# First edge layer of a two-layer graph network: places of 128 edges in place of 256

## The edit

Layer 0 gets places of 128 edges: 832 of them, each with one gather, one matmul call without accumulation and one add. Four places (a quad, 512 positions) are now one turn of the pipeline: 208 quads replace 220 pairs. VectorE adds four banks per turn where it added two. The banks 0 to 3 are used by every quad, and the matmul of a place waits for the add of the same bank in the quad before. The semaphores `summed[0]` and `added[0]` count places. Layer 1 keeps its pairs; the window tables of both layers get 7 columns of 128 in place of 4. Some buffers are shared to make room for the longer tables.

```diff
-SW = 2 * P
-W = (EN + NB * (SW - 1)) // SW
-W = -(-W // 20) * 20
-Q = -(-W // P)
+SW = P, 2 * P
+NW = [(EN + NB * (w - 1)) // w for w in SW]
+NW = [-(-NW[0] // 8) * 8, -(-NW[1] // 20) * 20]
+W = NW[1]
+Q = -(-NW[0] // P)
...
+QUADS = NW[0] // 4
...
-                at_least(pool, summed[0], q - TSLOTS + 1)
+                at_least(pool, summed[0], (q - TSLOTS + 1) * 4)
...
-            def add0(q, s, w, block):
-                if w == 0:
-                    dve.wait_ge(summed[0], q + 1)
-                    at_least(dve, added[0], q)
-                else:
-                    dve.wait_ge(added_first[0], q + 1)
+            def add0(q, w, block):
+                dve.wait_ge(summed[0], q * 4 + w + 1)
+                at_least(dve, added[0], q * 4 + w)
                 a = acc[:, ds(block * A0, A0)]
-                v.tensor_tensor(a, a, ps[:, 2 * (s % 2) + w, :], ALU.add).then_inc((added_first, added)[w][0], 1)
+                v.tensor_tensor(a, a, ps[:, w, :], ALU.add).then_inc(added[0], 1)
...
-                    v10 = blocks_of(q - 1, HALF)
-                    numbers0[:] = [v10[2 * k:2 * k + 2] for k in range(HALF)]
+                    n = min(HALF, QUADS - q + 1) if isinstance(q, int) else HALF
+                    v20 = blocks_of((q - 1) * 4, 4 * n)
+                    numbers0[0:n] = [v20[4 * k:4 * k + 4] for k in range(n)]
...
                 if behind:
-                    for w in range(2):
-                        add0(q - 1, s - 1, w, numbers0[t5][w])
+                    for w in range(4):
+                        add0(q - 1, w, numbers0[t5][w])
...
-                for w in range(2):
-                    last = a.activation(keyp[:, t5, 2 * w:2 * w + 2], rw0[:, s, 2 * w:2 * w + 2, 1:2].rearrange("p c o -> p (c o)"),
-                                        ACT.Identity, bias=base[:, ds(q * 2 + w, 1)])
+                for w in range(4):
+                    last = a.activation(keyp[:, t5, w:w + 1], rw0[:, s, w, 1:2], ACT.Identity, bias=base0[:, ds(q * 4 + w, 1)])
...
-                at_least(pe, added[0], q - 1)
-                for w in range(2):
-                    for cc in range(2):
-                        last = t.matmul(ps[:, 2 * (s % 2) + w, :], oh[:, s % 2, 2 * w + cc, :], xu[:, t5, 2 * w + cc, 3 * V:XU],
-                                        start=(cc == 0), stop=(cc == 1))
-                last.then_inc(summed[0], 1)
+                for w in range(4):
+                    at_least(pe, added[0], q * 4 + w - 3)
+                    t.matmul(ps[:, w, :], oh[:, s % 2, w, :], xu[:, t5, w, 3 * V:XU], start=True, stop=True).then_inc(summed[0], 1)
```

More of the change, by code:

```diff
@@ L42 @@
 PAIRS = W // 2
+QUADS = NW[0] // 4
 PTURNS = PAIRS // PSLOTS
+QTURNS = -(-QUADS // PSLOTS)
+QLAST = QUADS - (QTURNS - 1) * PSLOTS
 HALF = PSLOTS // 2
@@ L46 @@
 DUM = 20
-FILLS = W * SW // (P * DUM)
-assert FILLS * P * DUM == W * SW and HALF == TSLOTS
+ROWS = QTURNS * PSLOTS * 4 * P, W * SW[1]
+FILLS = [r // (P * DUM) for r in ROWS]
+assert all(f * P * DUM == r for f, r in zip(FILLS, ROWS)) and HALF == TSLOTS < QLAST <= PSLOTS
 assert PTURNS * PSLOTS == PAIRS and PSLOTS % TSLOTS == 0 and PSLOTS % 2 == 0
@@ L93, in program @@
         posD = [nc.dram_tensor(f"pos{l}", [P, EC], i32).ap() for l in range(2)]
-        eD = [nc.dram_tensor(f"sorted{l}", [W * SW, r], i32).ap() for l, r in ((0, R0), (1, R1))]
+        eD = [nc.dram_tensor(f"sorted{l}", [ROWS[l], r], i32).ap() for l, r in ((0, R0), (1, R1))]
         tabD = [nc.dram_tensor(f"windows{l}", [1, Q * P], i32).ap() for l in range(2)]
@@ L105, in program @@
         cst = sb("cst", [P, CW])
-        base = sb("base", [P, W])
+        both = sb("both", [P, W + 2 * 4 * RZ])
+        base, base0 = both[:, 0:W], both[:, 0:NW[0]]
+        assert NW[0] <= W + 2 * 4 * RZ
         rw0 = sb("rw0", [P, PSLOTS, 4, R0], i32)
-        rwz = sb("rwz", [P, 2, 4, RZ])
+        rwz = both[:, W:W + 2 * 4 * RZ].rearrange("p (s c r) -> p s c r", s=2, c=4)
         srec = sb("srec", [P, 2, CH * R1], i32)
         spos = sb("spos", [P, 2, CH], i32)
-        keyp = sb("keyp", [P, TSLOTS, 4])
-        tab = sb("tab", [P, LEAD + W], i32)
+        tab = sb("tab", [P, LEAD + NW[0]], i32)
         ps = ctx.enter_context(nc.psum_tensor("ps", [P, 8, 512], f32))
@@ L121, in program @@
         ident, tri, ones, iota = (cst[:, c:c + P] for c in (C_ID, C_TRI, C_ONE, C_IOTA))
+        keyp = tri[:, 0:TSLOTS * 4].rearrange("p (s c) -> p s c", s=TSLOTS)
         at = [0]
@@ L229, in program @@
         arep = ps[:, 2, 3 * P:4 * P]
-        rwf = rwz.rearrange("p s c r -> p (s c r)")
+        rwf = both[:, W:W + 2 * 4 * RZ]
         hT, hb = rwf[:, 0:2 * P], rwf[:, 2 * P:2 * P + F]
@@ L256, in loop, with pair_turns @@
             return eng.Fori(n0, n1)
-        def pair_turns(eng, one):
+        def pair_turns(eng, one, turns=PTURNS, last=PSLOTS):
             for s in range(PSLOTS):
                 one(0, s)
-            with loop(eng, 1, PTURNS - 1) as it:
+            with loop(eng, 1, turns - 1) as it:
                 for s in range(PSLOTS):
                     one(it, s)
-            for s in range(PSLOTS):
-                one(PTURNS - 1, s)
+            for s in range(last):
+                one(turns - 1, s)
         def at_least(eng, sem, value):
@@ L294, in fill @@
             eng.dma_start(eD[l].rearrange("(p n m) r -> p n (m r)", p=P, m=DUM),
-                          dummy[l].rearrange("p (o f) -> p o f", o=1).to_broadcast((P, FILLS, DUM * r))).then_inc(filled[l], 16)
+                          dummy[l].rearrange("p (o f) -> p o f", o=1).to_broadcast((P, FILLS[l], DUM * r))).then_inc(filled[l], 16)
         def send(sp, part):
@@ L317, in load_tables @@
             if l == 1:
-                sp.wait_ge(added[0], PAIRS)
+                sp.wait_ge(added[0], NW[0])
+            n = NW[l]
             sp.dma_start(tab[0:1, 0:LEAD], tabD[l][0:1, 0:LEAD]).then_inc(tab_in, 16)
-            sp.dma_start(tab[0:1, LEAD:LEAD + W], tabD[l][0:1, 0:W]).then_inc(tab_in, 16)
-            sp.dma_start(base[:, :], baseD[l][0:1, 0:W].to_broadcast((P, W))).then_inc(tab_in, 16)
+            sp.dma_start(tab[0:1, LEAD:LEAD + n], tabD[l][0:1, 0:n]).then_inc(tab_in, 16)
+            sp.dma_start((base0, base)[l], baseD[l][0:1, 0:n].to_broadcast((P, n))).then_inc(tab_in, 16)
             for h in range(2):
@@ L326, in records @@
         def records(sp, l, rw, used):
+            n, each, turns = ((4, 4, QTURNS), (2, 1, PTURNS))[l]
             def one(it, h):
-                at_least(sp, used, it * PSLOTS + (h - 1) * HALF)
-                sp.dma_start(rw[:, h * HALF:(h + 1) * HALF, :, :].rearrange("p s (w c) r -> p (s w) (c r)", w=2),
-                             eD[l][ds((it * 2 + h) * (HALF * 2 * SW), HALF * 2 * SW), :].rearrange("(q p c) r -> p q (c r)", p=P, c=2)
+                at_least(sp, used, (it * PSLOTS + (h - 1) * HALF) * each)
+                sp.dma_start(rw[:, h * HALF:(h + 1) * HALF, :, :].rearrange("p s (w c) r -> p (s w) (c r)", w=n),
+                             eD[l][ds((it * 2 + h) * (HALF * 4 * P), HALF * 4 * P), :].rearrange("(q p c) r -> p q (c r)", p=P, c=4 // n)
                              ).then_inc(rec_in[l][h], 16)
@@ L335, in records @@
                 one(0, h)
-            with loop(sp, 1, PTURNS) as it:
+            with loop(sp, 1, turns) as it:
                 for h in range(2):
@@ L383, in _ @@
             records(sp, 0, rw0, summed[0])
-            sp.wait_ge(summed[0], PAIRS)
+            sp.wait_ge(summed[0], NW[0])
             sp.dma_start(room[:, 0:S * S // 2 + V * S // 2], wbig).then_inc(wbig_in, 16)
@@ L474, in _ @@
             pool.wait_ge(h_stored, 48)
-            pair_turns(pool, gather0)
+            pair_turns(pool, gather0, QTURNS, QLAST)
             pool.wait_ge(filled[1], 16)
@@ L534, in ranks @@
                 c.link(v.tensor_copy(tot, ps[:, 0, 64:64 + NBE]))
-                c.link(v.tensor_scalar(nwin, tot, float(SW - 1), None, ALU.add))
+                c.link(v.tensor_scalar(nwin, tot, float(SW[l] - 1), None, ALU.add))
                 c.link(v.tensor_copy(nwi.bitcast(i32), nwin))
-                c.link(v.tensor_scalar(nwi.bitcast(i32), nwi.bitcast(i32), SW.bit_length() - 1, None, ALU.arith_shift_right))
+                c.link(v.tensor_scalar(nwi.bitcast(i32), nwi.bitcast(i32), SW[l].bit_length() - 1, None, ALU.arith_shift_right))
                 c.link(v.tensor_copy(nwin, nwi.bitcast(i32)))
@@ L540, in ranks @@
                 c.link(v.tensor_tensor(exc, wend, nwin, ALU.subtract))
-                c.link(v.tensor_scalar(exc, exc, float(SW), -1.0, ALU.mult, ALU.add))
+                c.link(v.tensor_scalar(exc, exc, float(SW[l]), -1.0, ALU.mult, ALU.add))
                 c.link(v.tensor_tensor(off, exc, ps[:, 0, 0:NBE], ALU.add))
@@ L633, in blocks_of @@
                 _, numbers = nc.values_load_multi_w_load_instructions(
-                    tab[0:1, ds(pair * 2 + LEAD, 2 * n)], engines=(mybir.EngineType.DVE,), min_val=0, max_val=NB - 1,
```

(47 more changed lines are left out.)

## The program it belongs to

```python
h = maximum(layernorm(x), 0)
# layer 0, one row per edge: xj = h[dst], r = edge_attr_4[:, :3], dist = edge_attr_4[:, 3:4]
m0, m1 = tensor_product(xj, (dist, r))        # four products of scalars and vectors
agg = segment_sum(merge(m0 + lin0(xj), m1 + lin1(xj)), src, num_segments=6250)
x = x + h + tensor_product(h, agg) + lin(h)
# layer 1, one row per edge: xj = h[src]; gated messages are summed by dst
h = maximum(layernorm(x), 0)
x = x + linear(h + segment_sum(sigmoid(edge_attr_16 @ W.T + b) * message(h[src], edge_attr_4), dst))
```

## The kernel as it stood

| what | value |
|---|---|
| time, median of 3 runs | 5808.98 us (5805.12 to 5809.37) |
| profiled execution, its own time | 5769.65 us |
| profiled execution, span | 5768.0 us |
| busy over the span: PE, DVE, ACT, POOL | 3109.8, 3035.5, 1464.8, 3369.6 us |
| gathers of layer 0 (880): busy, idle before them | 832.0, 469.8 us |
| gathers of layer 1 (880): busy, idle before them | 838.2, 748.0 us |
| granted TensorE clock, share of full speed, 1300 to 2300 us | 0.84 to 0.87 |

### Profiler output for the unedited kernel

How to read it: one execution, slowest core, us unless ns; L and a number is a source line. 1 busy time by engine, 2 the same in 40 slices (tenths; PEclk the granted TensorE clock), 3 DMA queues, 4 the chain that set the end, 5 groups by cost and what they waited for, 6 DMA issues and landing times.

```text
span 5768.0 us, 59972 instructions
## 1 busy us (share of the span) xinstructions
PE 3109.8 (54%) x15986; PEld 1917.2 (33%) x15986; DVE 3035.5 (53%) x4974; ACT 1464.8 (25%) x4824; POOL 3369.6 (58%) x3420
## 2 busy tenths in 40 slices
PE   0000000036676676747777667777846565565667
PEld 0000000012222222324554445455634444444445
DVE  7744381034454544535565555555755665565663
ACT  1000000023333333312221112121234444444443
POOL 2577777756666666645555555555255555555552
PEclk9999999988888888867887778877978888888888
DMA  5001000123333333443333223323344444444444
GB/s 179 6 7 41 9 9 10 28 64 93 92 94 93 93 95 92 90 63 87 88 94 82 81 80 83 85 80 86 99 114 115 119 115 113 120 120 119 119 112 75
DMA packets 556283, 481.88 MB, mean 84 GB/s; under 512 B 224454, under 2 KB 475592, under 8 KB 555848
## 3 DMA queue, kind: packets, MB, share of 16 engines
q0 software_dynamic: 153760, 303.39, 21.6%
q1 hardware_dynamic: 362664, 142.20, 9.3%
q10 hardware_dynamic: 39808, 35.70, 2.0%
HBM read 425.27 MB, written 55.72 MB: 83 GB/s over the span
## 4 chain that ended last, share of the span: by engine, by line
PE 29%; another core or an unknown queue 24%; issue 17%; POOL 13%; DVE 9%; ACT 5%; DVEq 1%; ACTq 1%; DMA 0%; SPq 0%; POOLq 0%
POOL sorted L423 13%; PE ps L1386 6%; PE ps L1186 5%; PE ps L1252 3%; PE ps L1136 3%; ACT acc L1093 3%; PE ps L1366 2%; DVE room L764 2%; PE ps L1281 2%; DVE acc L645 1%; PE ps L1243 1%; DVE room L628 1%; PE ps L1207 1%; PE ps L1293 1%
## 5 line engine op out<-in xcount | busy, mean ns | idle before, releaser
L423 POOL DMA_INDIRECT sorted<-srec,spos x1564 | 1646.5, 1053 | 1071.3 <-issue 458.3
L444 POOL DMA_INDIRECT acc<-t_rows,acc x880 | 838.2, 952 | 748.0 <-DVE acc L829 325.8
L1186 PE MATMUL ps<-room 128*128 128x512 f32 x1760 | 905.8, 676 | 597.7 <-DVE room L628 373.0
L444 POOL DMA_INDIRECT room<-h_rows,rw x880 | 832.0, 945 | 469.8 <-issue 264.8
L1386 PE MATMUL ps<-ws,acc 128*128 128x448 f32 x880 | 481.9, 679 | 580.2 <-ACT acc L1102 452.2
L1186 PEld LDWEIGHTS ps<-room 128*128 128x128 f32 x1760 | 369.7, 218 | 1133.1 <-issue 768.2
L645 DVE TENSOR_TENSOR acc<-acc,ps 128x512 f32 x440 | 301.7, 686 | 659.4 <-remote 431.1
L856 DVE TENSOR_TENSOR acc<-acc,ps 128x768 f32<-128x768 f32 x220 | 209.7, 953 | 497.3 <-ACT rwz L1080 311.9
L1386 PEld LDWEIGHTS ps<-ws,acc 128*128 128x128 f32 x880 | 177.1, 223 | 730.1 <-ACT acc L1102 483.0
L764 DVE TENSOR_TENSOR room<-ps,room 128x1536 f32<-128x1536 f32 x148 | 260.0, 1756 | 202.8 <-remote 129.1
L1366 PEld LDWEIGHTS ps<-acc 128*128 128x128 f32 x1760 | 319.0, 225 | 109.5 <-issue 108.2
(11 more groups left out here) (170 smaller groups left out, 5000.6 us busy)
## 6 DMA issues: line engine op xcount, KB each, us to landing
room<-h_columns SPq DMA_DIRECT2D x784, 128.0 KB
sorted<-srec,spos POOLq DMA_INDIRECT x1564
sorted<-acc ACTq DMA_DIRECT2D x1, 14080.0 KB, 54.0
room<-h_rows,rw POOLq DMA_INDIRECT x880
acc<-sorted SPq DMA_DIRECT2D x44, 320.0 KB
acc<-t_rows,acc POOLq DMA_INDIRECT x880
srec<-in_rec POOLq DMA_DIRECT2D x46, 272.0 KB
t_rows<-base ACTq DMA_DIRECT2D x49, 176.0 KB
```

What stands on the lines that cost most here:

```text
L423: nc.gpsimd.indirect_dma_start(out=eD[l], out_offset=bass.IndirectOffsetOnAxis(ap=spos[:, h, k:k + 1], axis=0), in_=srec[:, h, k * r:(k + ...
L444: nc.gpsimd.indirect_dma_start(out=dst, out_offset=None, in_=table, in_offset=bass.IndirectOffsetOnAxis(ap=idx, axis=0)).then_inc(done, 16)
L1186: last = t.matmul(ps[:, 2 * (s % 2) + w, :], oh[:, s % 2, 2 * w + cc, :], xu[:, t5, 2 * w + cc, 3 * V:XU], start=(cc == 0), stop=(cc == 1))
```

## On the chip

New time over old: 1.0041, so close to no change.

The changed kernel takes 5809.92 us, the median of 42 runs (5747.41 to 5862.33), beside 5780.63 us for the kernel before, 42 runs taken in turn with it on the same chip (5745.78 to 5834.10). The ratio of the two is 1.0041, with a 95% interval of 1.0024 to 1.0058: 0.4% slower, some 24 us, where 5% of the gathers of layer 0 are gone. The ratio compares fast runs alone, which leaves out those more than 1.5% above the fastest run of their kernel, so it is nearer to 1 than the ratio of the two medians.

A forecast was written before the change was run, and what follows sets the result against it. VectorE was to bound layer 0's edge stage: 4.38 + 1.60 + 0.85 = 6.83 us per turn, 208 turns taking 1421 us in place of 1274, 147 us more, taken as about 130: 5940 us, between 5745 and 6000.

The forecast's parts named there:

- Gathers as what would bring the gain: Edge stage of layer 0: GpSimd issues gathers at 1.45 us each; 48 fewer would give back 70 us.
- a stall that comes with the flow of gathers and that more work on VectorE doesn't shorten: VectorE's long idle piece before layer 0's adds, taken as fixed: 277.4 us over 173 turns, 1.60 us per turn.
- The work added: VectorE in layer 0's edge stage: four adds in place of two, 4.38 us per turn from 3.0, 1.37 us more.
- Layer 1 as a picture of the changed layer 0: Layer 1, with more VectorE work per turn, shows such a pace: 1.80 us per gather, 7.2 us per turn.
- The single set of banks: Layer 0's edge stage: a matmul now waits for the add of the quad just before; no separate size given.
- The longer tables: The table loops grow a little, which doesn't move the end; no size given.
- The strongest way to the other side: Layer 0: long idle only waits for rows, four adds fill it, gathers keep 1.45 us: 5739 us; chance of faster 0.30.

The follow-up runs named there:

- copy of the kernel before: The kernel before with a second load of the block numbers written in, which was not in the program that ran; ratio 1.0004 (0.9975 to 1.0033).

## Looking back

### Why the prediction was wrong

The measured outcome is 0.4% slower (ratio 1.0041, interval 1.0024 to 1.0058; 5809.92 us); 5940 us was forecast, 2.3% slower. The direction came true, at less than a fifth of the size: about 130 us were forecast, some 24 us measured.

- **Main cause.** VectorE's work per turn grew, and that lengthened the turn by as much as the 12 saved turns were worth. Its shares were tried in separate runs. The adds: the kernel before, with each add done twice and nothing else changed, took 1.0046 of its time (1.0023 to 1.0069). The block numbers: the changed kernel, with them loaded once and the adds' addresses thus computed once, took 0.9896 of the time of the kernel before (0.9853 to 0.9938), and with two of its four adds cut to one column 0.9914 (0.9882 to 0.9946): either part taken away, the 12 saved turns showed as a gain. Turn by turn: 220 turns of 5.90 us became 208 of 6.26 us, 1297.5 us and 1302.1 us. How the loss divides between adds, loads and address operations isn't shown, nor in which stage the 24 us of the ratio lie.
- **Gathers as what would bring the gain: right.** 48 gathers fewer at 1.45 us were to give 70 us; the 12 turns are worth 71 us at the pace of before. The Trainium skill's page "Perfetto Trace Analysis", section "Identifying the Most-Contended Engine", tells its reader to optimize first the engine with the highest occupancy, TensorE being judged otherwise. Between 1300 and 2300 us that was GpSimd, 653 us busy beside VectorE's 487. 5% of its gathers went away and the time rose. The change added work to VectorE as well, so this is no clean test of the rule, but occupancy alone would not have led to the outcome: GpSimd depended on buffers that VectorE and TensorE give back, and over the stage its waits for TensorE's sums rose from 14.0 to 210.9 us.
- **The step that failed: "a stall that comes with the flow of gathers and that more work on VectorE doesn't shorten".** The pieces of 7 to 8 us ahead of the adds were taken as fixed, so that every microsecond of work would come on top. They were mostly fillable. In the kernel before with its adds done twice, VectorE had 294 us more of adds, and the stage became 33 us longer: the idle time ahead of the adds without a visible releaser was 45.7 us, and 440.0 us in a copy of the kernel before on the same chip, and all the idle time ahead of them was 387.6 us in place of 668.6. In the changed kernel the part without a visible releaser is 93.6 us, where it was 431.1. That VectorE picks up again 0.65 us ahead of GpSimd was read as two engines held by one thing. It fits as well that both wait for the same sum; what delays that sum is not shown.
- **The work added was sized too small.** The forecast had 1.37 us per turn, two adds of 686 ns. The trace has 2.31 us. A turn without waits went from 2.89 to 4.76 us, 1.87 us more, as an add now starts 0.90 us behind the one ahead of it, with a register operation for its address in between. The load of block numbers went from 2.3 to 4.5 us every five turns, 0.44 us per turn. The 0.94 us beyond the 1.37 are work on VectorE's queue that doesn't count as busy, and the forecast left it out. Of the 2.31 us about 1.95 filled time in which VectorE had waited, and 0.36 lengthened the turn. The two errors had opposite signs; the first was the larger.
- **Layer 1 as a picture of the changed layer 0: wrong.** It gave 7.2 us per turn, the changed layer 0 has 6.26. Layer 1 itself has other work on more engines and stayed at 1.81 us per gather.
- **The single set of banks: not what slows the turn.** The prediction named it, that a matmul waits for the add of the turn just before, as working the same way. A fifth bank in the changed kernel cut TensorE's waits for adds from 284.5 to 61.0 us and gave nothing back (1.0105 beside 1.0053 without it).
- **The longer tables: right that they don't matter.** Layer 0's table was ready at 397.3 us in place of 391.3, layer 1's at 923.0 us in place of 904.4, but the first gather starts at 1186.2 us in both.
- **The strongest way to the other side, 5739 us or 1.2% faster:** the idle piece is only waiting, four adds fill it and the gathers keep their pace, 5.8 us per turn. Of this the filling came true and the pace did not. The changed kernel with block numbers loaded once, still with four adds, came near it: 1.0% faster than the kernel before, 5758.72 us on a chip where that one took 5830.31. There the register work was gone, so with it away the change has its gain even with four adds.

### What to carry to other kernels

A change that takes work from the engine that looks like the pace setter has to be priced on the engine that gives its buffers back, and that price includes what runs on its queue: register loads and address arithmetic don't count as busy, and here 20 numbers cost 4.5 us of it every five turns. Idle time without a visible releaser isn't proof of a fixed stall; add work and see how much of it is absorbed, before a forecast treats it as untouchable. Where a gain of one stage is 1% of the program, compare that stage and its turns, since the time of the rest moves by as much.

### What the runs showed of the hardware

- A register load of block numbers on VectorE's queue took longer with more numbers: as the median between 1300 and 2300 us 2.3 us for ten (1.06 to 2.31) and 4.5 us for twenty (1.69 to 4.66), and 4.05 us for twenty in the changed kernel on another chip.
- The register operations of the adds on VectorE's queue, 0.057 us as the median, took up to 0.70 us in the changed kernel (1300 to 2300 us) and up to 1.40 us in the same kernel on another chip. With those of the neighbouring lines, four to nine in each 80 us looked at took 0.35 us or more, and the next add stood behind a pause at 1342.54, 1434.42 and 1557.34 us (2.09, 1.70 and 1.74 us). On the line of the adds the longest in the kernel before was 0.064 us, with its adds done twice 0.057 us, and with the block numbers loaded once 0.065 us. The Trainium skill's page "Advanced Engine Details and Errata", section "ISA Cache", gives each engine an instruction cache of two lines of 256 instructions (TensorE a larger one); no run here shows whether these stretches are fills of it, and their cause stays open.
- The unchanged output stage took 57 us at a granted clock of 0.97 in one kernel and 77 us at 0.67 in the other, and 94 us at 0.52 in the copy of the kernel before: the same work at the level of 2.4 GHz, between the two, and almost wholly at 1.2 GHz. TensorE was busy nearly all of that time. The 42 runs of the kernel before spread over 88 us; between these three executions this stage alone differs by up to 37 us. The page "TensorE: Matmul & The Clock Gate" of the Trainium skill, section "What's actually happening", says that activity lifts the throttle; in the changed kernel TensorE was busy through the whole of 5720 to 5770 us, and its granted clock still was 1.00 up to 5724 us and 0.50 from 5730 to 5770 us. So here the measurement differs from the rule. Two of the windows, in the columns of the output stage's rows above:

```profile
5720.00:5724.00 4.00, 4.00 (x23) 2.75 (x23) 0.89 (x2) 0.64 (x2) 0.00 (x0) 1.00 0.00 0
5730.00:5735.00 5.00, 5.00 (x13) 3.02 (x13) 0.00 (x0) 0.00 (x0) 0.00 (x0) 0.50 0.00 0
```
